# First expert product with stationary expert weights, loaded for each tile, and biases outside TensorE

### What is the reference?

```python
probs = softmax(x_flat @ router_w.T)
top_k_probs, top_k_idx = top_k(probs, 2)
top_k_probs /= top_k_probs.sum(-1) + 1e-8
for e in range(8):
    h = gelu_tanh(x_flat @ w1[e].T + b1[e])      # 256 -> 1024
    out_e = h @ w2[e].T + b2[e]                  # 1024 -> 256
    output += cw[:, e:e+1] * out_e
x = x + tanh(g_ffn[1]) * output
```

### Which lines change?

The weights of the first product become the stationary operand and the rows the moving one, so that the hidden activations come out with the hidden index on the partitions. The bias is then a column per partition and goes into the gelu activation, in eight instructions of 128 columns; the hidden turns and their copies are gone. The first product has two PSUM places, the second product two. The second bias stays in SBUF for all experts and is added by VectorE as it reads PSUM. w1 is no longer held for all experts: SyncE loads the 1 MB of the tile's expert from HBM into one of two buffers.

```diff
-        w1 = words(E * DC * FF, front0)
+        w1 = [words(DC * FF, front0 + k * DC * FF) for k in range(2)]
+        hid_acc = [pa_flat[:, 0:FF], pa_flat[:, FF:2 * FF]]
+        y_acc = [pf[:, 1, 0:D], pf[:, 2, 0:D]]
...
+            def load_w1(m, par):
+                at = owner_i[:, m:m + 1] if isinstance(m, int) else owner_i[:, bass.ds(m, 1)]
+                e = sp.value_load(at, min_val=0, max_val=E - 1)
+                sp.dma_start(w1[par], t["w1"][bass.ds(e, 1), :, :].rearrange("e p n -> (e p) n")).then_inc(w1_in[par], 16)
+
             sp.wait_ge(tiles_ready, 1)
+            load_w1(0, 0)
+            load_w1(1, 1)
             sp.wait_ge(scattered, 16 * 2 * NT)
...
+            def expert_tile(m, par, ahead):
                 if ahead >= 3:
                     sp.wait_ge(row_turned, m + 3)
                     load_rows(m + 3)
+                if ahead >= 2:
+                    sp.wait_ge(hid_made, m * 2 + 2)
+                    load_w1(m + 2, par)
                 sp.wait_ge(y_ready, m + 1)
...
-            with act.Fori(0, MOE_TILES) as m:
-                act.wait_ge(hid_made, m + 1)
-                nc.scalar.activation(hid, pa_flat[:, 0:FF], ACT.Gelu_apprx_tanh).then_inc(hid_ready, 1)
+            def gelu(m, par):
+                ...
+                for f in range(FC):
+                    if f % 4 == 0:
+                        act.wait_ge(hid_made, m * 2 + f // 4 + 1)
+                    n = slice(f * P, (f + 1) * P)
+                    v = nc.scalar.activation(hid_t[par][:, n], hid_acc[par][:, n], ACT.Gelu_apprx_tanh,
+                                             bias=bias_up[:, bass.ds(e * FC + f, 1)])
...
-                nc.vector.tensor_copy(row_out, pa[:, 2, 0:D]).then_inc(y_ready, 1)
+                nc.vector.tensor_tensor(row_out, y_acc[par], bias_y[:, bass.ds(e * D, D)], ALU.add).then_inc(y_ready, 1)
...
-            def up(m, e):
+            def up(m, par):
                 pe.wait_ge(row_t_ready, m + 1)
-                pe.wait_ge(bias_up_in, m * 16 + 16)
-                for n in range(2):
+                pe.wait_ge(w1_in[par], m // 2 * 16 + 16 if isinstance(m, int) else (m - par) * 8 + 16)
+                for f in range(FC):
                     for k in range(DC):
-                        mm(pa[:, n, :], row_t[:, k * P:(k + 1) * P], w1[:, bass.ds((e * DC + k) * FF + n * 512, 512)], start=k == 0, stop=False)
-                    v = mm(pa[:, n, :], ones3[0:3, :], bias_up[0:3, n * 512:(n + 1) * 512], start=False, stop=True)
-                v.then_inc(hid_made, 1)
+                        v = mm(hid_acc[par][:, f * P:(f + 1) * P], w1[par][:, k * FF + f * P:k * FF + (f + 1) * P],
+                               row_t[:, k * P:(k + 1) * P], start=k == 0, stop=k == 1)
...
+            def expert_tile(m, par):
+                if not isinstance(m, int) or m + 1 < MOE_TILES:
+                    up(m + 1, 1 - par)
+                if not isinstance(m, int) or m + 2 < MOE_TILES:
+                    turn_rows(m + 2)
+                down(m, par)
```

More of the change, by code:

```diff
@@ L90, in build @@
         tile_no = words(MOE_TILES)
-        ones3 = words(P // 2).bitcast(BF16)
+        bias_up = words(E * FC)
         txt_bias = words(DC * (B * M + 2)).rearrange("p (c m) -> p c m", c=DC)
@@ L197, in build @@
         row_out = words(D, late0 + 2 * D)
-        bias_up = words(FF // 2, late0 + 3 * D).bitcast(BF16)
-        bias_y = words(D // 2, late0 + 5 * D).bitcast(BF16)
         rho_back = [words(2 * UN, feat0 + u * DC * UN).rearrange("p (k n) -> p k n", k=2) for u in range(UNITS)]
         rows4 = [words(NTU * D, feat0 + u * DC * UN).rearrange("p (i d) -> p i d", i=NTU) for u in range(UNITS)]
-        hid = words(FF, ring0)
-        hid_t = words(FF, ring0 + FF)
+        hid_t = [words(FF, ring0 + k * FF) for k in range(2)]
+        bias_y = words(E * D, ring0 + 2 * FF)
         back = words(2 * NT * D, feat0).rearrange("p (i k d) -> p i k d", k=2, d=D)
@@ L220, in build @@
         q_mask = stage[:, 2, 704:704 + B * M].bitcast(I32)
-        bias_all = stage[:, 1, 768:848]
-        bias_left = stage[:, 1, 848:928]
-        bias_part = [a.bitcast(BF16) for a in (stage[:, 1, 928:968], stage[:, 1, 968:1008], stage[:, 2, 616:656])]
         v_short = stage[:, 3, :].rearrange("p (b h e) -> p b h e", b=B, h=H)
@@ L229, in build @@
         outs_d = nc.dram_tensor("outs_d", (MOE_TILES * P, D), F32, kind="Internal").ap()
-        bias_d = nc.dram_tensor("bias_d", (3, E, FF + D), BF16, kind="Internal").ap()
         pa = ctx.enter_context(nc.psum_tensor("pa", [P, 4, 512], F32))
@@ L251, in build @@
         ones_set = sem("ones_set")
-        bias_split = sem("bias_split")
-        bias_out = sem("bias_out")
         zeroed = sem("zeroed")
@@ L328, in build @@
         experts_in = sem("experts_in")
+        w1_in = [sem(f"w1_in_{k}") for k in range(2)]
         picks_in = sem("picks_in")
@@ L337, in build @@
         row_landed = sem("row_landed")
-        bias_up_in = sem("bias_up_in")
         bias_y_in = sem("bias_y_in")
@@ L343, in build @@
         hid_ready = sem("hid_ready")
-        hid_turned = sem("hid_turned")
-        hid_t_ready = sem("hid_t_ready")
         y_made = sem("y_made")
@@ L376, in _ @@
                      (gate_bias, t["gate_bias"].partition_broadcast(P)), (q_mask, t["q_mask"].partition_broadcast(P)),
-                     (bias_all, t["expert_bias"]),
+                     (bias_up, t["bias_up"]),
                      (bv, t["bv"].partition_broadcast(P)), (bo, t["bo"].partition_broadcast(P)),
@@ L403, in _ @@
             load_rows_of(1)
-            sp.wait_ge(bias_split, 1)
-            for k in range(3):
-                sp.dma_start(bias_d[k].rearrange("e (q n) -> (e q) n", n=80), bias_part[k]).then_inc(bias_out, 16)
+            sp.wait_ge(ones_set, 1)
             sp.dma_start(rows_d.rearrange("(p i) d -> p i d", p=P),
@@ L425, in _ @@
                     for e in range(E):
-                        sp.dma_start(w1[:, e * DC * FF:(e + 1) * DC * FF], t["w1"][:, e * DC * FF:(e + 1) * DC * FF]).then_inc(experts_in, 16)
                         sp.dma_start(w2[:, e * FC * D:(e + 1) * FC * D], t["w2"][:, e * FC * D:(e + 1) * FC * D]).then_inc(experts_in, 16)
@@ L430, in _ @@
                 rho_load(u)
+            sp.wait_ge(h_used, RING + UNITS * IT * ROUND)
+            sp.dma_start(bias_y, t["bias_y"].partition_broadcast(P)).then_inc(bias_y_in, 16)
+            tile_at_i = tile_at[0:1, :].bitcast(I32)
             owner_i = owner[0:1, :].bitcast(I32)
-            tile_at_i = tile_at[0:1, :].bitcast(I32)
-            sp.wait_ge(bias_out, 48)
+            def load_w1(m, par):
+                at = owner_i[:, m:m + 1] if isinstance(m, int) else owner_i[:, bass.ds(m, 1)]
+                e = sp.value_load(at, min_val=0, max_val=E - 1)
+                sp.dma_start(w1[par], t["w1"][bass.ds(e, 1), :, :].rearrange("e p n -> (e p) n")).then_inc(w1_in[par], 16)
             sp.wait_ge(tiles_ready, 1)
+            load_w1(0, 0)
+            load_w1(1, 1)
             sp.wait_ge(scattered, 16 * 2 * NT)
-            def expert_of(m):
-                at = owner_i[:, m:m + 1] if isinstance(m, int) else owner_i[:, bass.ds(m, 1)]
-                return sp.value_load(at, min_val=0, max_val=E - 1)
             def place_of(m):
@@ L447, in load_rows @@
                 sp.dma_start(row_in, rows_d[place_of(m), :]).then_inc(row_landed, 16)
[L449 to L455, removed]
             load_rows(0)
-            load_bias_up(0)
-            load_bias_y(0)
             sp.wait_ge(row_turned, 1)
             load_rows(1)
-            sp.wait_ge(hid_made, 1)
-            load_bias_up(1)
             sp.wait_ge(row_turned, 2)
             load_rows(2)
[L467 to L470, removed]
+            def expert_tile(m, par, ahead):
                 if ahead >= 3:
@@ L476, in expert_tile @@
                 sp.dma_start(dst, row_out).then_inc(y_stored, 16)
[L477 to L483, removed]
+            with sp.Fori(0, (MOE_TILES - 3) // 2) as g:
+                expert_tile(g * 2, 0, 3)
+                expert_tile(g * 2 + 1, 1, 3)
+            for m in range(MOE_TILES - 3, MOE_TILES):
+                expert_tile(m, m % 2, MOE_TILES - 1 - m)
             for n in range(0, NT, 4):
@@ L494, in _ @@
             pool.memset(neg_half, -0.5)
-            pool.memset(ones3, 1.0)
             pool.iota(steps128, [[P, NT]], base=0, channel_multiplier=0, allow_small_or_imprecise_dtypes=True)
@@ L643, in _ @@
                 front(i)
-            act.wait_ge(bias_out, 48)
+            act.wait_ge(setup_read, 1)
             act.wait_ge(v_rest_in, 16 * TQ * B)
@@ L672, in _ @@
             nc.scalar.preload_act_table(ACT.Gelu_apprx_tanh)
-            with act.Fori(0, MOE_TILES) as m:
-                act.wait_ge(hid_made, m + 1)
-                nc.scalar.activation(hid, pa_flat[:, 0:FF], ACT.Gelu_apprx_tanh).then_inc(hid_ready, 1)
+            owner_i = owner[0:1, :].bitcast(I32)
+            def gelu(m, par):
```

(61 more changed lines are left out.)

### What does the profiler show before the change?

The page is one execution under the profiler, slowest core; times in us unless marked ns, Lnnn a source line. Parts: engine busy times, 40 slices in busy tenths (PEclk is TensorE's granted clock), DMA queues, the critical chain, the costliest instruction groups (busy, mean ns, idle before and its releaser), DMA issues.

```text
span 1764.4 us, 25585 instructions
## 1 busy us (share of the span) xinstructions
PE 1327.4 (75%) x8027; PEld 711.2 (40%) x8028; DVE 1107.4 (63%) x2416; ACT 964.4 (55%) x1454; POOL 97.1 (6%) x129
## 2 busy tenths in 40 slices
PE   4565666787887887887878876767735999999970
PEld 2343544543443443443444432111012565566540
DVE  3589779789889889889988985444043222222213
ACT  0122122598798789789789899999921011011100
POOL 0000000000000000000000000111101000000006
PEclk8677677799999999999999998777667999999995
DMA  6910000000000000000000000900001000000004
GB/s 208 362 65 0 0 0 0 1 1 2 2 2 2 10 3 1 2 2 0 10 3 0 3 3 12 389 17 27 26 9 40 31 28 28 30 31 28 27 30 134
DMA packets 47319, 69.08 MB, mean 39 GB/s; under 512 B 6706, under 2 KB 40103, under 8 KB 44700
## 3 DMA queue, kind: packets, MB, share of 16 engines
q1 hardware_dynamic: 44188, 59.95, 9.8%
q0 software_dynamic: 3072, 8.39, 1.5%
HBM read 38.53 MB, written 29.68 MB: 39 GB/s over the span
## 4 chain that ended last, share of the span: by engine, by line
PE 32%; ACT 24%; issue 22%; DVE 17%; ACTq 1%; POOL 1%; DMA 1%; SPq 1%; DVEq 0%; POOLq 0%
ACT arena L606 22%; PE pa L1676 8%; PE pa L1691 8%; PE pr L1513 3%; PE pf L1491 2%; DVE arena L959 2%; PE pf L1683 2%; DVE arena L954 2%; ACT arena L576 2%; DVE arena L820 2%; PE pa L1677 1%; PE pf L1451 1%; DVE arena L823 1%; DVE arena L1330 1%; PE pf L1471 1%
## 5 line engine op out<-in xcount | busy, mean ns | idle before, releaser
L606 ACT ACTIVATE arena<-arena 128x512 f32<-128x512 f32 x1248 | 775.3, 708 | 55.3 <-PE pr L1513 36.3
L1513 PE MATMUL pr<-arena 128*32 128x512 f32 x2496 | 374.8, 672 | 146.4 <-ACT arena L606 143.0
L675 ACT ACTIVATE arena<-pa 128x1024 f32<-128x1024 f32 x39 | 39.9, 1024 | 329.8 <-PE pa L1677 329.8
L1513 PEld LDWEIGHTS pr<-arena 128*32 128x32 f32 x2496 | 59.2, 113 | 329.7 <-ACT arena L606 279.0
L1676 PE MATMUL pa<-arena 128*128 x312 | 152.8, 612 | 0.8 <-DVE arena L1302 0.6
L1691 PE MATMUL pa<-arena 128*128 x624 | 141.9, 379 | 0.5 <-DVE arena L1307 0.5
L557 ACT ACTIVATE arena<-arena 128x1232 f32<-128x1232 f32 x32 | 39.4, 1230 | 164.7 <-DVE arena L823 164.7
L1691 PEld LDWEIGHTS pa<-arena 128*128 128x128 f32 x624 | 115.0, 189 | 16.0 <-issue 0.9
L1302 DVE COPY arena<-pf 128x256 f32<-128x256 f32 x39 | 16.6, 425 | 154.1 <-PE pf L1668 154.1
L1312 DVE COPY arena<-pa 128x256 f32<-128x256 f32 x39 | 16.6, 425 | 134.8 <-PE pa L1693 134.8
L1471 PE MATMUL pf<-arena 128*128 128x512 f32 x128 | 81.3, 793 | 15.5 <-DVE arena L903 15.5
(11 more groups left out here) (265 smaller groups left out, 1847.3 us busy)
## 6 DMA issues: line engine op xcount, KB each, us to landing
rows_d<-arena SPq DMA_DIRECT2D x1, 16512.0 KB, 51.9
arena<-in_w SPq DMA_DIRECT2D x16, 1024.0 KB, 20.7
arena<-rows_d SPq DMA_DIRECT2D x39, 128.0 KB, 2.0
outs_d<-arena SPq DMA_DIRECT2D x39, 128.0 KB, 1.7
arena<-in_x SPq DMA_DIRECT2D x2, 1024.0 KB, 11.4
out<-arena SPq DMA_DIRECT2D x4, 512.0 KB
rho_d<-arena SPq DMA_DIRECT2D x64, 20.0 KB
arena<-rho_d SPq DMA_DIRECT2D x4, 320.0 KB, 3.1
```

Source lines behind the costliest of these rows:

```text
L606: nc.scalar.activation(ring[:, k % RING, :], feat_t[:, u, c, :], ACT.Tanh, bias=col).then_inc(h_ready, 1)
L1513: v = mm(pr[32 * j:32 * j + 32, :], window[:, c, 31 - r:63 - r], ring[:, kk % RING, :], start=r == 0 and c == 0, stop=last)
```

### How long did it take before?

| what | value |
|---|---|
| median of 3 runs | 1771.93 us (1771.59 to 1772.19) |
| profiled execution, span | 1764.4 us |
| TensorE busy over the span | 1327.4 us (75%), mean granted clock 0.883 |
| ScalarE, VectorE busy | 964.4 us (55%), 1107.4 us (63%) |
| expert loop | about 1343 to 1711 us, 39 tiles |
| one tile: start of the row turns (L1668) at 1506.23 and at 1515.57 us | 9.34 us |
| the hidden turns (L1683), start to the next product's start | 1510.28 to 1511.21 us |
| one run of bias matmuls (L1677, L1693) | 0.39 us, 0.28 us |

### What was predicted before the run?

It took the late w1 load to bound each expert tile: 3.5 + 0.3 + 7.0 = 10.8 us, 11.3 with a lower clock. About 37 tiles at +2.0 us give +73, shorter ends return some 4: 1841 us, range 1795 to 1890.

### Did it help?

New time over old: 1.0804, so slower.

The changed kernel takes 1913.07 us (median of 4 runs, 1910.47 to 1917.39) beside 1771.76 us for the kernel before on the same chip: a ratio of 1.0804, 95% interval 1.0787 to 1.082, that is 141 us slower. The profiled execution spans 1909.4 us, with a mean granted clock of 0.835 (before: 1764.4 us and 0.883).

What follows compares the result with a forecast made beforehand.

Steps and rivals of the forecast that it cites:

- That w1 would be the new wait, and why: Expert loop: SyncE issues w1's 1 MB only after the row turns, leaving only the 3.6 us second product before its use.
- The chain of 7 us: Expert loop, row turns to w1 landed: 1.1 us to row load, 1.4 us to next issue, landing 2.7 plus 1.7 us.
- TensorE's own work, 7.4 us a tile: Expert tile: first product about 3.5 us, row turns 0.27 us, second product 3.6 us; TensorE would need 7.4 us.
- Eight activations with a bias: ScalarE in each tile: eight small activations at some 0.4 to 0.6 us each replace one of 1.02 us and fit.
- which stretches the first product by up to 1 us: 11.3 us as the likely period: Expert loop: TensorE idles a third of the time, the clock drops, and a tile goes from 10.8 to 11.3 us.
- the likely case: Expert loop: a tile period of 11.3 us, about 37 tiles waiting, 37 x 2.0 = +73 us.
- the clock term: First product in the expert loop: a clock of 0.7 stretches it by up to 1 us; likely period 11.3 us.
- a mean clock of 0.7: Clock expected in the expert loop, taken from stages where TensorE was busy 60 to 70%.
- The way to the other side: Expert loop: load lands within 4 us, issued within a microsecond; tile 8.8 us, kernel 1750 us; faster had 8%.

### Why was the prediction right in direction and wrong in size?

The main cause of the 141 us: each tile's 1 MB of w1 is asked for too late, so that TensorE waits 3.6 us in each of 36 tiles, and the wait also halves TensorE's clock for most of the product behind it. With the order of two issues on SyncE exchanged, and nothing else, the changed kernel took 1698.0 us in place of 1913.1, beside 1770.6 for the kernel before.

The whole sum, each term a difference between two kernels' times. Each begins where the one before it ends, so the total must come out (141 or 142 us, by which timing of the kernel before is taken); what the runs show is what each term stands for. The wait term compares two kernels that both run their products at the upper clock, one with the late issue and extra matmuls in the wait, one with the early issue.

| term | us | from |
|---|---|---|
| the change with w1 already there, mainly work off TensorE | -80 | weights loaded for two tiles only (one run), 1690.7, less before, 1770.6 |
| transfers that share the chip with the work | +7 | loads issued early, 1698.0, less 1690.7 |
| wait that no work covers | +132 | wait filled with extra matmuls, 1829.7, less 1698.0 |
| lower clock because of that wait | +83 | change as it stands, 1913.1, less 1829.7 |
| sum | +142 | measured +141 |

Point by point:

- **That w1 would be the new wait, and why: right.** The prediction read from the loop that the load is issued behind the row turns and needed after one second product of 3.6 us. In the trace after, TensorE's idle time before the first product is 130 us, 128.9 of it ended by that transfer.
- **The chain of 7 us: right.** It was made of 1.1 us to the row load, 1.4 us to the next issue and 4.4 us to landing; the trace shows 1.0, 1.27 and 4.9, together 7.2 us. The Trainium skill, "DMA: Bandwidth & Descriptors", section "Rules for kernel authors", says to issue a transfer early, compute, and wait for it late. The runs agree: the same transfers, with 4.8 us of TensorE's work between issue and use in place of 1.3, turned +141 us into -73.
- **TensorE's own work, 7.4 us a tile: right.** Without the loads a tile took 7.26 us, 2.1 us less than the 9.34 before: 0.93 us of hidden turns, 0.8 us in the first product (4.36 to 3.57 us, as the bias matmuls left), and the rest in the second product and its bias. Eight activations with a bias took 2.3 us a tile, less than forecast, and held nobody up.
- **"which stretches the first product by up to 1 us: 11.3 us as the likely period": this step failed.** The term was right in kind and mis-sized. The first product took 6.29 us, most of it at the lower clock, and 3.67 us when extra matmuls filled the wait, so the clock cost 2.6 us a tile, and 83 us of the kernel. The sum allowed 0.5 us in the likely case, 19 us in all. The tile shown took 13.7 us, 13.5 in the mean, and the time lies 23 us above the range of 1795 to 1890. Without the clock term the same sum gives 37 x (10.8 - 9.34) - 4 = +50 us, 1822 us; the kernel with its wait filled by extra matmuls took 1829.7. So the wait was priced well and the clock at less than a quarter of what it cost.
- **Why it was mis-sized.** The prediction took a mean clock of 0.7 from stages that were busy 60 to 70% and did not ask where in the tile it would be low. By its own figure a product of 3.5 us becomes 5.0 us at 0.7, 1.5 us more; it wrote up to 1 us, and put half of that into the sum without a reason. The mean in this loop is 0.75 to 0.77, close to the 0.7. But it is a mean of stretches at 1.00 and at 0.50. In the tile shown the clock fell about two microseconds into the wait, and rose again only 5.5 us after work had resumed. So all the work done in the low stretch was first product, which sets the chain, and none was second product, which was hidden behind the transfer. The Trainium skill, "TensorE: Matmul & The Clock Gate", section "HAM oscillation — how this bites in real kernels", describes this pattern: a wait for a transfer in every round lowers the clock, and every round starts cold. The trace agrees in 32 of the 36 tiles that wait, where the product takes 6.3 to 6.5 us; one product ran at full clock after a wait of 3.5 us. With half the bytes and 1.8 to 2.5 us of idle time 11 of 36 were slow.
- **The way to the other side**, a tile of 8.8 us by a quick landing, did not come about: 4.9 us was the median, never under 4.7.

### What carries over to other kernels?

A double buffer hides a transfer only as far as work lies between its issue and its use, and the issue may come much later than the buffer is free. Look for what stands before it in its queue: here an unrelated wait for the row turns, and a row load behind it, took away 3.5 us of cover, as much as the whole wait. Where TensorE would wait in each round of a loop, price the work behind the wait at the lower clock as well, not only at the mean clock of a stage, and see whether that work or some other is on the chain. For waits of some 3.5 us that price came true here in nearly every tile, for waits of some 2 us in a third of them.

### What did the runs show of the hardware?

- Matmuls whose results nobody reads, put into a wait, made the kernel 83 us faster (1913.1 to 1829.7) by keeping the clock at 1.00.
- The clock took longer to come back than to fall: down some 2 us after the last matmul, up 5.5 us after the next, in the tile shown. After 1.9 us of idle time both a slow and a full-speed product occurred, and after 3.5 us too, though there only once at full speed.
- A load of 1 MB landed in 4.9 us, of 512 KB in 3.4 us, of 128 KB in 2.0 us (medians), each issued by SyncE in this loop.
- A float32 product with 128 moving columns and a new 128x128 weight load each time keeps up with one of 512 columns at the same clock: 32 instructions in 3.67 us in the kernel with the extra matmuls, and in the kernel before 8 instructions in 3.7 us (4.36 us less some 0.6 for the two bias matmuls).
